# Row statistics of a normalization moved from VectorE to ScalarE and GpSimd

## The edit

VectorE no longer takes the statistics (bn_stats, bn_aggr and two one-column steps). ScalarE makes a copying pass whose accumulator gives the row's sum; GpSimd multiplies it by -1/512; ScalarE makes a squaring pass with that as bias, whose accumulator gives the sum of squared differences; GpSimd scales it and adds epsilon, and goes on as before with the power of -0.5 and the product. Both passes write their full output to the buffer that the normalization overwrites. The later jobs are placed three slots or more further behind (rstd 8 to 12, norm 8 to 11, xt 6 to 10, xnT 9 to 12), and gate and up may start 11 slots behind the out projection instead of 8.

```diff
-GAP = 8
+GAP = 11
...
             act.put(s + 3, "h2", c, n)
             pool.put(s + 5, "res", c, n)
-            dve.put(s + 5, "stats", c, n)
-            pool.put(s + 8, "rstd", c, n)
-            act.put(s + 8, "norm", c, n)
-            pe.put(s + 6, "xt", c, n)
-            act.put(s + 9, "xnT", c, n)
+            act.put(s + 6, "sum", c, n)
+            pool.put(s + 9, "mean", c, n)
+            act.put(s + 8, "square", c, n)
+            pool.put(s + 12, "rstd", c, n)
+            act.put(s + 11, "norm", c, n)
+            pe.put(s + 10, "xt", c, n)
+            act.put(s + 12, "xnT", c, n)
...
+            def mean(c, tb):
+                pool.wait_ge(sum_ready, TBB * c + tb + 1)
+                nc.gpsimd.tensor_scalar(moments[tb][:, 0:1], moments[tb][:, 0:1], -1.0 / DM, None, ALU.mult
+                                        ).then_inc(mean_ready, 1)
+
             def rstd(c, tb):
-                pool.wait_ge(stats_ready, TBB * c + tb + 1)
+                pool.wait_ge(square_ready, TBB * c + tb + 1)
+                nc.gpsimd.tensor_scalar(moments[tb][:, 1:2], moments[tb][:, 1:2], 1.0 / DM, EPS, ALU.mult, ALU.add
+                                        ).then_inc(var_ready, 1)
+                pool.wait_ge(var_ready, TBB * c + tb + 1)
                 nc.gpsimd.tensor_tensor(moments[tb][:, 1:2], moments[tb][:, 1:2], eps_e[:, :], ALU.pow
                                         ).then_inc(rstd_part, 1)
...
+                elif name == "sum":
+                    act.wait_ge(h2_ready[n], 16 * (c + 1))
+                    if c > 0:
+                        act.wait_ge(filled, FILLED["xt", c - 1, n])
+                    nc.scalar.activation(xn2[n], h2[c % 2][:, n, :], ACT.Copy, accum_out=moments[n][:, 0:1]
+                                         ).then_inc(sum_ready, 1)
+                elif name == "square":
+                    act.wait_ge(sum_ready, TBB * c + n + 1)
+                    act.wait_ge(mean_ready, TBB * c + n + 1)
+                    nc.scalar.activation(xn2[n], h2[c % 2][:, n, :], ACT.Square, bias=moments[n][:, 0:1],
+                                         accum_out=moments[n][:, 1:2]).then_inc(square_ready, 1)
                 elif name == "norm":
                     act.wait_ge(rstd_ready, TBB * c + n + 1)
-                    if c > 0:
-                        act.wait_ge(filled, FILLED["xt", c - 1, n])
+                    act.wait_ge(square_ready, TBB * c + n + 1)
...
-                if name == "stats":
-                    dve.wait_ge(h2_ready[n], 16 * (c + 1))
-                    nc.vector.bn_stats(ln[:, 0:6], h2[c % 2][:, n, :]).then_inc(bn_part, 1)
-
-                    dve.wait_ge(bn_part, TBB * c + n + 1)
-                    nc.vector.bn_aggr(moments[n][:, 0:2], ln[:, 0:6]).then_inc(var_ready, 1)
-                    dve.wait_ge(var_ready, TBB * c + n + 1)
-                    nc.vector.tensor_scalar(moments[n][:, 1:2], moments[n][:, 1:2], EPS, None, ALU.add
-                                            ).then_inc(stats_part, 1)
-                    nc.vector.tensor_scalar(moments[n][:, 0:1], moments[n][:, 0:1], -1.0, None, ALU.mult
-                                            ).then_inc(stats_ready, 1)
-                elif name == "out":
+                if name == "out":
```

More of the change, by code:

```diff
@@ L289, in lm_tower_kernel @@
         token = ra.cut([NB * TBB], I32)
-        ln = ra.cut([6])
         rt = Region()
@@ L419, in lm_tower_kernel @@
         h2_ready = [sem(f"h2_with_residual{tb}") for tb in range(TBB)]
-        stats_part = sem("ln_stats_part")
-        stats_ready = sem("ln_stats_ready")
-        bn_part = sem("ln_bn_stats_ready")
+        sum_ready = sem("ln_rows_summed")
+        mean_ready = sem("ln_mean_ready")
+        square_ready = sem("ln_squares_summed")
         var_ready = sem("ln_variance_ready")
@@ L715, in _ @@
                         rstd(c, n)
+                    elif name == "mean":
+                        mean(c, n)
                     elif name == "szg":
```

## The program it belongs to

```python
def _layernorm(x, axis=-1, eps=1e-05):
    m = jnp.mean(x, axis=axis, keepdims=True)
    v = jnp.var(x, axis=axis, keepdims=True)
    return (x - m) / jnp.sqrt(v + eps)

h = probs[x]                          # 4096 rows of 512
h = h + ssm(_layernorm(h))            # conv, scan over 16 states x 1024 channels, gate, out_proj
h = h + ffn(_layernorm(h))            # down(silu(gate(x)) * up(x)), 512 -> 1376 -> 512
```

## Where the time went without the edit

| what | before |
|---|---|
| time, median of 3 runs | 2426.84 us (2425.1 to 2428.03) |
| the profiled execution | 2427.11 us, span 2425.3 us |
| VectorE busy | 2210.1 us, 91% |
| TensorE matmul busy | 2178.5 us, 90% |
| GpSimd busy | 1780.6 us, 73% (the scan stage alone: far more) |
| ScalarE busy | 1640.4 us, 68% |
| chain that ended last | VectorE 48%, issue 19%, TensorE 16%, GpSimd 10%, ScalarE 4% |

### Its profile

One profiled execution on the slowest core, in us unless ns is written; L12 is line 12 of the kernel. 1 busy time (PEld: TensorE's weight loads), 2 busy tenths in 40 slices (PEclk: granted clock), 3 DMA queues, 4 the chain that ended last, 5 costly groups with the idle time before them and its releaser, 6 DMA issues.

```text
span 2425.3 us, 33906 instructions
## 1 busy us (share of the span) xinstructions
PE 2178.5 (90%) x11323; PEld 1588.1 (65%) x11352; DVE 2210.1 (91%) x1783; ACT 1640.4 (68%) x4349; POOL 1780.6 (73%) x1631
## 2 busy tenths in 40 slices
PE   7999998657989898998989898989898989898999
PEld 3666666545757585757576767676666666676756
DVE  6888888999999999999999999999999999999940
ACT  3767875756767676767676767676767776776632
POOL 0111110568899999999999989899999999999932
PEclk9999999656999999999999999999999999999999
DMA  4333335213122222222121213131313131313000
GB/s 150 109 128 109 108 115 185 87 42 89 47 84 70 72 71 71 85 61 92 52 92 48 100 45 105 36 105 35 105 35 105 36 113 38 107 40 100 23 14 13
DMA packets 90452, 189.15 MB, mean 78 GB/s; under 512 B 12206, under 2 KB 45614, under 8 KB 90278
## 3 DMA queue, kind: packets, MB, share of 16 engines
q1 hardware_dynamic: 76454, 153.44, 19.2%
q0 software_dynamic: 9216, 25.17, 4.6%
q10 hardware_dynamic: 4608, 8.39, 0.9%
HBM read 143.47 MB, written 43.50 MB: 77 GB/s over the span
## 4 chain that ended last, share of the span: by engine, by line
DVE 48%; issue 19%; PE 16%; POOL 10%; ACT 4%; DMA 2%; DVEq 0%; POOLq 0%; SPq 0%; ACTq 0%
DVE psum L1313 38%; POOL work L691 7%; DVE work L1326 6%; PE psum L773 4%; PE psum L869 2%; PE psum L887 2%; PE psum L881 2%; DMA work<-token_r,work 1%; DVE work L1237 1%; PE psum L800 1%; PE psum L790 1%; ACT work L1018 1%; DVE work L1246 1%; PE psum L909 1%; POOL work L672 1%
## 5 line engine op out<-in xcount | busy, mean ns | idle before, releaser
L691 POOL TENSOR_TENSOR work<-work 128x1024 f32<-128x1024 f32 x512 | 1227.0, 2401 | 67.7 <-DVE psum L1313 35.5
L1313 DVE TENSOR_TENSOR_SCAN psum<-psum,work 128x1024 f32<-128x1024 f32 x512 | 1171.4, 2288 | 0.0
L1140 ACT ACTIVATE psum<-work,small 128x255 f32<-128x255 f32 x2048 | 845.8, 458 | 0.0
L909 PE MATMUL psum<-ident,work 128*128 128x128 f32 x4096 | 595.7, 293 | 200.1 <-DVE work L1326 200.0
L909 PEld LDWEIGHTS psum<-ident,work 128*128 128x128 f32 x4096 | 498.1, 150 | 385.2 <-DVE work L1326 231.7
L1326 DVE TENSOR_TENSOR work<-psum,work 128x1024 f32<-128x1024 f32 x512 | 625.4, 1221 | 43.5 <-DVE psum L1313 1.9
L881 PE MATMUL psum<-work,ffw 128*128 128x256 f32 x2816 | 650.1, 379 | 0.8 <-ACT work L1085 0.8
L881 PEld LDWEIGHTS psum<-work,ffw 128*128 128x128 f32 x2816 | 516.2, 190 | 67.2 <-issue 6.7
L1056 ACT ACTIVATE small<-psum 128x4 f32<-128x4 f32 x448 | 77.2, 172 | 444.4 <-DVE work L1326 443.4
L887 PE MATMUL psum<-ffw,work 128*128 128x512 f32 x704 | 323.4, 593 | 0.0
L773 PE MATMUL psum<-ident,work 128*128 128x128 f32 x2048 | 242.8, 278 | 22.8 <-DVE work L1229 22.8
(11 more groups left out here) (108 smaller groups left out, 1594.0 us busy)
## 6 DMA issues: line engine op xcount, KB each, us to landing
work<-bc SPq DMA_DIRECT2D x128, 512.0 KB, 4.2
work<-chan SPq DMA_DIRECT2D x64, 512.0 KB, 3.5
chan<-work SPq DMA_DIRECT2D x32, 512.0 KB, 4.4
chan<-work SPq DMA_DIRECT2D x16, 1024.0 KB, 7.2
work<-widx SPq DMA_DIRECT2D x16, 512.0 KB, 3.6
out<-work ACTq DMA_DIRECT2D x32, 256.0 KB, 2.0
ffw<-in_wT SPq DMA_DIRECT2D x2, 2048.0 KB, 10.6
work<-ids_a SPq DMA_DIRECT2D x8, 256.0 KB, 3.5
```

What stands on the lines that cost most here:

```text
L691: ins = nc.gpsimd.tensor_tensor(dbu[at % ND], dtu[pair % 2][:, e % 2, :].rearrange("p (a t) -> p a t", a=1).broadcast_to([P, QN, TB]), b_r ...
L909: mm = nc.tensor.matmul(p_yt[:, e % 2, b2, :], hc[at % NG][:, i, P * b2:P * b2 + P], ident[:], is_transpose=True, start=(q % QP == 0 and i ...
L1140: nc.scalar.activation(hq[at % 2][:, i, 1:TB], tiles[pair % 2][:, e % 2, 0, 1:TB], ACT.Exp, scale=a_neg[:, n:n + 1]).then_inc(da_ready, 1)
L1313: nc.vector.tensor_tensor_scan(h, h, dbu[at % ND].rearrange("p i t -> p (i t)"), 0.0, ALU.mult, ALU.add).then_inc(scanned, 1)
```

## On the chip

The edit hardly moved the run time (+0.27%).

The changed kernel takes 2433.87 us (median of 7, 2431.4 to 2435.09) against 2426.84 us: ratio 1.0027, 95% interval 1.0016 to 1.0039. It is slower by 0.3%, although VectorE does 26 us less.

A forecast was written before the change was run, and what follows sets the result against it. VectorE's quad loop was taken as the bound, GpSimd close behind: VectorE alone would give 2384 us, but GpSimd's 32 - 13 = 19 us per stretch, 24 us over 512 quads, gave 2404 us, range 2384 to 2422.

The forecast's parts named there:

- counted for nothing: ScalarE's two passes of about 0.71 us plus accumulator read per block, some 58 us, taken as free: 68% busy, a quad ahead.
- The gain per statistics step: VectorE's quad loop: 35 us less between 800 and 2300 us, 1.34 us per step, 43 us over all 32 steps.
- GpSimd's slack: GpSimd, 800 to 2300 us: waits of 25.0 and 6.9 us let it run about 32 us shorter; new steps take 13.
- The way in which I said it could turn slower: GpSimd loses its lead over ScalarE, decays come late, VectorE waits about 1 us at 64 places: 2448 us; slower, chance 0.09.

## Looking back

### Why the prediction was wrong

Forecast was 2404 us (2384 to 2422), 23 us faster; measured were 2433.87 us, 7 us slower.

- **The main cause is the gap of eleven quads, which crowds GpSimd at the start of each chunk.** It pushes gate and up to the end of the chunk, so that the products on GpSimd that follow them run into the next chunk's first slots: slots 0, 1, 3 and 4 hold four of these jobs instead of two in slots 0 and 2, beside two gathers in slot 3 and a product for the next pair of channel blocks in slot 5. In the kernel before, with the statistics left on VectorE and only that number raised from 8 to 11, the time rose from 2427.06 to 2448.74 us (with all the later slots of the change, 26 us instead of 22). The move of the statistics by itself, in the old slots and with ScalarE scaling its own sum, brought it down from 2428.04 to 2407.91 us. The change does both, and the dearer part won. With 2.1 us per chunk of GpSimd's crowded products left out, and everything else of the change in place, it took 2405.98 us. No run put the gap alone back in the changed kernel, so how the loss divides between the gap and the later slots of the follow-up jobs is not shown.

- **The step that failed:** "the new gap ... moves gate and up by about three slots, into slots that TensorE had free, with nothing on the path". I looked at TensorE alone. The free slots were there, but the jobs that follow each gate and up tile moved too, and met GpSimd where its lead (from the end of its product to the start of the scan that takes it) is smallest: 1.8 us at slot 5 before, 0.8 us after. On TensorE it was not free of cost either: held back until slot 16, TensorE was busy in slots 15 and 16 for 44.7 of 101.8 us (before 97.6 of 101.8, summed over chunks 2 to 14), and then worked through slots 18 to 24 nearly without a pause (332.8 of 333.5 us, before 316.5 of 326.8). VectorE waits for it in slot 24, 0.49 us per chunk more.

- **How it was paid.** By the distances between scans, moving the statistics would have saved VectorE 33 us. GpSimd, late from slot 5 on, gave ScalarE its small steps late, and about 24 us went there (slots 10, 13 and 14), 5 us into slot 4, where the scan behind it comes late, and 8 us into the wait for TensorE. ScalarE stood 36.6 us between 800 and 2300 us in front of the squaring pass and 18.4 us in front of the normalization; the decays queued behind came late, and the scan, which had never waited, waited 15.1 us for them and 5.0 us for GpSimd. The plan made it worse by putting each small step one GpSimd slot behind the ScalarE slot that needs it: with both steps one slot earlier the kernel took 2417.89 us, and no scan waited for ScalarE. Taking away the first of the two waits alone changed nothing (2433.57 us): ScalarE then stood in front of the second. The Trainium skill, PSUM — Partial Sum Buffer, section Engine vs sequencer instructions, calls the queues of ScalarE, VectorE and GpSimd "strict FIFO". The trace agrees: in one chunk of the changed kernel, decays whose buffer was free at 1308.01 us started at 1310.94 us, behind the waiting pass.

- **ScalarE "counted for nothing": right for its work, wrong for its waits.** In the old slots the same two passes cost the scan 0.6 us of waiting for ScalarE between 800 and 2300 us.

- **The gain per statistics step was mis-sized.** I took busy time and idle time, 1.34 us. The quads that held a step were 4.73 and 4.38 us long and 3.53 us without: 1.19 and 0.84 us by the unrounded starts, 33 us in all rather than 43. There is a gap of 0.1 us between a scan and the multiplication that reads it, which such a step partly fills, and the steps overlap at their ends.

- **GpSimd's slack was read as a sum.** I took its 32 us of waiting as room in which it could run, and set its new small steps, 13 us, against it. The steps were sized right (13.7 us with their waits). But of its waiting for ScalarE, 23.3 of 25.1 us over chunks 2 to 14 lie at the first product job of gate and up, in the middle of the chunk, and cannot be spent at the chunk's start. Its lead by slot would have shown the place. That the move in the old slots gained 20 us, close to the 23 forecast, does not confirm the sum: there VectorE waited 3.8 us for TensorE and 1.1 us for GpSimd between 800 and 2300 us.

- **The way in which I said it could turn slower was the right one, mis-sized:** ScalarE standing at the squaring pass and the normalization. I gave VectorE 64 waits of 1 us and the whole kernel a chance of 0.09. Over the whole scan stage (its first scan starts at 449 us) VectorE waited 17.8 us for ScalarE, in 15 places, and 6.7 us for GpSimd.

What stays open: of the 33 us that leave VectorE, the kernel in the old slots shows only 20. By the pitch of its quads 0.46 us per chunk, 7 us, went into a wait for TensorE in slot 8. The trace suggests why: TensorE is never idle there in slots 4 to 8 (243.0 of 243.0 us over chunks 2 to 14, before 250.2 of 251.5), so part of what VectorE gave up in slot 7 comes back as a wait for TensorE's own work. That is read from busy time, with modelled ends of the matmuls, and no run tried it.

### What to carry to other kernels

When a plan moves one engine's work later, follow all the jobs that hang behind it, on every engine, to the slots where they land, and ask for the lead of each engine there; slack summed over a stage says nothing of where it lies. A small step that an engine must wait for in the middle of its stream should be placed no later in the producer's order than in the consumer's: that alone was worth 16 us here. Doing it in the consumer, as a scale in the pass, helps only if no other late step waits behind it; here one did, and nothing was gained until the slots were put back as well. And a change that moves work and moves the schedule is two changes: each alone would have shown 20 us gained and 22 us lost.

### What was not expected of the hardware

- An accumulating pass of ScalarE over 128x512 is two instructions: 0.61 us for the copy or 0.71 us for the square, and 0.19 us to read the accumulator.
- GpSimd's one-column steps take 0.19 to 0.25 us, but the power of -0.5 on one column 0.57 us.
- The GpSimd product behind the residual's indirect DMA, in slots 8 and 11, is recorded with 2.94 us instead of 2.36, in the kernel before and after alike. That is no slower product: its record starts 0.55 us before the DMA's ends (1306.55 and 1307.10 us in one chunk of the changed kernel), and from that end it takes 2.39 us. Behind the gathers of slot 3, where the records do not overlap, it takes 2.36 us.
